# Where the early weight loads of the next expert stand in the gather queue of a mixture-of-experts layer

### What does this kernel compute?

```python
def _expert(x, Wg, Wu, Wd):
    return silu(x @ Wg.T) * (x @ Wu.T) @ Wd.T          # H = 1024, I = 2048
x = layernorm(x + attention(x))
shared = _expert(x, Wg_s, Wu_s, Wd_s)
scores, idx = top_k(sigmoid(x @ Wr.T + rb), 2)
cw = (one_hot(idx, 8) * scores[..., None]).sum(-2)
out = shared
for e in range(8):
    out = out + cw[..., e:e+1] * _expert(x, Wg[e], Wu[e], Wd[e])
x = layernorm(x + out)
```

### Which lines change?

Three things change in the order in which GpSimd issues. The early loads, which stood ahead of a block's own gathers (pair 0 of the next group in the second block, pairs 1 and 2 in the third), now stand between them: in the second block the next group's pair 0 after the block's pair 1, and its pair 1 after the block's pair 2; in the third block its pair 2 after the block's pair 1. In the last block the same places are taken by pairs 0 and 1 of the shared expert. Pair 4 is let go by a semaphore of its own (`s_d4`), which TensorE raises when the last 128 tokens of a block are through pair 4, and not when the whole down part is done. In the last phase the gathered results use other buffers: tiles 2, 3, 8 and 9 now go to `yc`, over the first half of `xb`, and need no wait for the shared expert's pair 0, and shared pairs 4 and 5 are issued one by one between the gathers of tiles 0, 1, 2 and 3.

```diff
+AHEAD = {(1, 1): [(2, 0)], (1, 2): [(2, 1)], (2, 1): [(1, 2)]}
...
+    xb0 = pos[0] - 4 * 8 * T // 2
...
-    yb = [sb(f"yb{q}", 4096, off=ring0 + 16384 * q) for q in range(4)]
+    yb = [sb(f"yb{q}", 4096, off=ring0 + 16384 * q) for q in range(2)]
+    yc = sb("yc", 4096, off=xb0)
...
-    YBUF = [0, 0, 1, 1, 0, 0, 2, 2, 3, 3, 4, 4, 0, 0, 1, 1]
+    YBUF = [0, 0, 5, 5, 1, 1, 0, 0, 5, 5, 2, 2, 1, 1, 0, 0]
 
     def yslot(f, k):
-        buf = ya if YBUF[f] == 0 else yb[YBUF[f] - 1]
+        buf = {0: ya, 5: yc}.get(YBUF[f]) or yb[YBUF[f] - 1]
...
+        s_d4 = sem("pair4_read")
...
-            if s >= 4:
+            if s == 4 and prev > 0:
+                gp.wait_ge(s_d4, prev)
+            elif s >= 4:
                 gp.wait_ge(s_dmm, d)
...
             for b in range(1, NBLK):
                 if b + 1 < NBLK:
                     gather_x(b + 1)
-                if b % 3 == 1 and b + 2 < NBLK:
-                    gather_pair(b + 2, 0)
-                if b % 3 == 2 and b + 1 < NBLK:
-                    for s in range(1, NSP):
-                        gather_pair(b + 1, s)
                 for s in range(0 if b % 3 else NSP, NPAIR):
                     gather_pair(b, s)
-            for s in range(4):
+                    for nb, ns in AHEAD.get((b % 3, s), ()):
+                        if b + nb < NBLK:
+                            gather_pair(b + nb, ns)
+                        else:
+                            pair_free(gp, NBLK + 1, ns)
+                            shared_pair(ns)
+            for s in range(2, 4):
                 pair_free(gp, NBLK + 1, s)
                 shared_pair(s)
...
-                elif YBUF[f] > 0:
+                elif YBUF[f] in (1, 2):
                     gp.wait_ge(s_umm, G_OF[NBLK] + 8 * YBUF[f])
...
             gather_y(0)
+            pair_free(gp, NBLK + 1, 4)
+            shared_pair(4)
             gather_y(1)
-            for s in range(4, NPAIR):
-                pair_free(gp, NBLK + 1, s)
-                shared_pair(s)
             gather_y(2)
+            pair_free(gp, NBLK + 1, 5)
+            shared_pair(5)
             gather_y(3)
...
-            def down_part(s, c, hst, ready):
+            def down_part(s, c, hst, ready, last=False):
...
+                if s == 4 and last:
+                    mm.then_inc(s_d4, 1)
```

More of the change, by code:

```diff
@@ L247, in build_program @@
         s_xg = [sem(f"xg{q}") for q in range(4)]
-        s_yg = [sem(f"yg{q}") for q in range(10)]
+        s_yg = [sem(f"yg{q}") for q in range(12)]
         s_sinit = sem("state_init")
@@ L817, in _ @@
                     for c in range(nsub(b)):
-                        down_part(s, c, HST, (lambda ki: G_OF[b] + ki + 1) if c == 0 else None)
+                        down_part(s, c, HST, (lambda ki: G_OF[b] + ki + 1) if c == 0 else None, c == nsub(b) - 1)
             te.wait_ge(s_x2ld, 16)
```

### What did one profiled run look like?

How to read it: one execution, slowest core, us unless ns; L and a number is a source line. 1 busy time by engine, 2 the same in 40 slices (tenths; PEclk the granted TensorE clock), 3 DMA queues, 4 the chain that set the end, 5 groups by cost and what they waited for, 6 DMA issues and landing times.

```text
span 1858.8 us, 34862 instructions; the slowest of 8 cores (1833.4 to 1858.8 us)
## 1 busy us (share of the span) xinstructions
PE 1672.8 (90%) x13024; PEld 1066.1 (57%) x13024; DVE 665.6 (36%) x1322; ACT 420.0 (23%) x907; POOL 246.2 (13%) x273
## 2 busy tenths in 40 slices
PE   5998998989799998898897998989979989996896
PEld 2444554545444446776675766767757667752342
DVE  2445777767635211211111111212111212213766
ACT  2233444535321111111111111112111111111100
POOL 2000000000000112112022022121220221112222
PEclk9999999989999999899999999999999989999898
DMA  9945111212395648569299297593993965699875
GB/s 159 182 71 92 58 58 58 76 40 84 70 198 93 113 117 168 103 128 178 53 165 183 50 181 138 104 185 71 172 172 56 190 133 108 122 208 231 268 228 172
DMA packets 61538, 243.33 MB, mean 131 GB/s; under 512 B 17536, under 2 KB 21760, under 8 KB 54976
## 3 DMA queue, kind: packets, MB, share of 16 engines
q0 software_dynamic: 41360, 169.67, 53.0%
q1 hardware_dynamic: 20016, 71.43, 10.8%
HBM read 713.41 MB, written 47.71 MB: 409 GB/s over the span
## 4 chain that ended last, share of the span: by engine, by line
PE 60%; DMA 26%; DVE 6%; issue 5%; ACT 1%; POOL 1%; another core or an unknown queue 1%; DVEq 0%; ACTq 0%; POOLq 0%; SPq 0%
PE PS L728 31%; PE PS L739 11%; DMA spare<-WALL,idxw 10%; DMA ring<-WALL,idxw 9%; PE PS L497 9%; PE PS L616 3%; DMA yb<-YS,idxy 2%; DMA wv<-WV 2%; PE PS L598 1%; DMA OUT<-xf 1%; PE PS L591 1%; DVE bst L1144 1%; PE PS L765 0%; DVE sst L1203 0%
## 5 line engine op out<-in xcount | busy, mean ns | idle before, releaser
L728 PE MATMUL PS<-xgt,ring 128*128 128x256 bf16 (+1 forms) x3776 | 373.6, 263 | 47.7 <-DMA ring<-WALL,idxw 30.9
L1255 DVE TENSOR_TENSOR hbuf<-sg,PS 128x256 bf16<-128x256 bf16 (+2 forms) x432 | 183.4, 426 | 613.3 <-PE PS L728 555.8
L739 PE MATMUL PS<-ring,hbuf 128*128 128x512 bf16 x1760 | 386.4, 380 | 4.5 <-DVE xf L1464 2.2
L728 PEld LDWEIGHTS PS<-xgt,ring 128*128 128x128 bf16 x3776 | 331.5, 101 | 88.0 <-issue 54.4
L956 ACT ACTIVATE sg<-PS 128x256 bf16<-128x256 f32 (+2 forms) x432 | 166.3, 388 | 697.9 <-PE PS L728 559.6
L739 PEld LDWEIGHTS PS<-ring,hbuf 128*128 128x128 bf16 x1760 | 172.1, 98 | 209.2 <-issue 8.5
L728 PE MATMUL PS<-xgt,spare 128*128 128x256 bf16 (+1 forms) x2112 | 216.8, 267 | 38.3 <-DMA spare<-WALL,idxw 32.3
L728 PE MATMUL PS<-xb,ring 128*128 128x512 bf16 x1024 | 224.9, 382 | 24.4 <-DVE hbuf L1255 23.2
L728 PEld LDWEIGHTS PS<-xgt,spare 128*128 128x128 bf16 x2112 | 190.7, 102 | 64.3 <-issue 42.7
L424 POOL DMA_INDIRECT ring<-WALL,idxw x105 | 104.1, 992 | 779.9 <-PE PS L728 378.6
L728 PEld LDWEIGHTS PS<-xb,ring 128*128 128x128 bf16 x1024 | 100.5, 99 | 147.5 <-issue 29.9
(11 more groups left out here) (212 smaller groups left out, 1196.1 us busy)
## 6 DMA issues: line engine op xcount, KB each, us to landing
ring<-WSH POOLq DMA_DIRECT2D x12, 2048.0 KB
YS<-xf SPq DMA_DIRECT2D x39, 512.0 KB
xf<-XR SPq DMA_DIRECT2D x16, 512.0 KB, 3.6
X1F<-xf SPq DMA_DIRECT2D x16, 512.0 KB, 2.7
xf<-X1F SPq DMA_DIRECT2D x16, 512.0 KB
OUT<-xf SPq DMA_DIRECT2D x16, 512.0 KB
xp<-XPW POOLq DMA_DIRECT2D x4, 1024.0 KB, 43.9
xb<-XW POOLq DMA_DIRECT2D x4, 1024.0 KB, 88.6
```

Source lines behind the costliest of these rows:

```text
L728: mm = te.matmul(bank(2 * up + c % 2, 0, n), pair_buf(seq, q)[:, up * 4096 + k * 512 + ii * 128:up * 4096 + k * 512 + (ii + 1) * 128], rhs ...
L739: mm = te.matmul(bank(4 + 2 * (c % 2) + oh), hbuf[:, ki * hst + c * 128:ki * hst + c * 128 + 128], ring[s][:, w0:w0 + 512], start=(ki == 0 ...
L1255: ve.tensor_tensor(hout, sg[:, (m % 2) * 512:(m % 2) * 512 + n], bank(2 + m % 2, 0, n), ALU.mult).then_inc(s_h, 1)
```

### How long did it take before?

| what | value |
|---|---|
| time, median of 3 runs | 1860.42 us (1857.04 to 1863.4) |
| the profiled execution | 1860.36 us, span 1858.8 us on core 7 (all cores 1833.4 to 1858.8) |
| busy, core 7 | PE 90%, PEld 57%, DVE 36%, ACT 23%, POOL 13% |
| mean granted TensorE clock, core 7 | 0.961 |
| PE waits for DMA spare<-WALL (line 728) | 32.3 us, 6 times, longest 7.5 |
| PE waits for DMA ring<-WALL (line 728) | 30.9 us, 7 times, longest 7.7 |
| PE waits for DVE hbuf (line 1255) | 26.2 us, 9 times, longest 18.2 |
| PE waits for ACT sg (line 956) | 12.5 us, 8 times, longest 3.8 |

### Did it help?

New time over old: 0.9668, so faster.

The changed kernel takes 1802.1 us against 1859.7 us, a ratio of 0.9668 with a 95% interval of 0.9616 to 0.9719. On another chip the same kernel gave 0.9606 (0.9554 to 0.9659).

What follows compares the result with a forecast made beforehand. TensorE was taken to be bound by DMA arriving late behind other loads in one queue. Savings of 36 us (routed phase) and 18 us (last phase) made 54 us, so 1806 us was expected, between 1780 and 1840.

Steps and rivals of the forecast that it cites:

- The reading of the stall: Routed phase: empty gathers wait behind early loads; afterwards second block starts near 986, third at 1017 instead of 1022.7, without stall.
- The size in the routed phase: Routed phase: the new places of the early loads save 6 us a group, 36 us for six groups.
- The release of pair 4: Routed phase: letting pair 4 go earlier gives next to nothing.
- the overlap: Routed phase: pair 3 fills the queue meanwhile, so pair 4's earlier release gives next to nothing.
- The last phase: Last phase: gathered results queue behind only shared pair 4, no longer pairs 4 and 5; 18 us back.
- The way to the other side: Routed phase: pairs taking 17.5 us delay every third block some 6 us, about 1878 us in all; chance of slower 0.04.

### Why the time came out as predicted, and which steps did not

**The main cause.** The kernel took 1802.1 us and not 1859.7 (ratio 0.9668), because most gathers that move nothing no longer stand behind early loads of the next expert's weights in one in-order queue. (Three blocks of 256, 128 and 256 tokens form a group and run mostly one expert, whose weights come in six pairs of slabs, 0 to 5; only the first block has to load them, and for the other two each pair's gather is empty but still waited for.) On one core the empty gather of pair 0 for the second block, issued at 951.8, came through after 41.1 us before; now the second block begins 42.2 us and not 51.6 after the first. With the new load order in the routed phase and nothing else the ratio was 0.9807, 36 us; with the early loads of the shared expert's pairs 0 and 1 added it was 0.9706. With only the last phase changed it was 0.9963 and with only the earlier release of pair 4 0.9968, both too small to be told from nothing by their intervals. The forecast was 1806 us.

**The reading of the stall: right.** The prediction said that the second and third block of each group wait for empty gathers behind three early loads, that after the change the second block would start at once and meet one stall at its pair 3, ended some 64 us after the first block's start, and that the third block would start clean. One detail was misread: pair 3 of the new expert was not among what the empty gather of pair 0 stood behind, as its last packet came at 945.7 and that gather was issued at 951.8; pairs 4, 5 and the early pair 0, with two token gathers, took the 45.8 us from 947.1 to 992.9, so some 15 us a pair still comes out. On the same core and group of the changed kernel pair 3 came 64.0 us after the first block's start; the third block came after 76.5 us (74.7 predicted, 80.4 before), and its first 144 matmuls took 15.9 us instead of 18.6. When the early pair 1 was moved one place further back, the stall moved from pair 3 to pair 4, and the ratio was 0.9553 (0.9463 to 0.9644), lower than with the change but with an interval that overlaps its own.

**The size in the routed phase: low, and right for the slowest core only.** Predicted were 36 us, 6 us in each of six groups. The prediction's own terms give more for the group that it worked out: the third block 5.7 us earlier and 2.7 us back in its first matmuls, 8.4 us; why it took 6 it does not say. That group gained 6.6 us, 3.9 and 2.7. In the mean of the eight cores a group went from 123.5 to 116.4 us, 7 us, and the first group, which the sum had left out, from 124 to 115 us: 52 us in all. The core that is the slowest now gained less: core 5 went from 955.4 to 918.8 us, 37 us. That the total was met within 4 us is in part luck: the time is that of the slowest core, and that it would gain 15 us less than the mean the prediction had not argued.

**The release of pair 4: wrong.** The change lets the buffer of pair 4 go in the middle of a block's down part instead of at its end. This was to be worth next to nothing, since pair 3 would fill the queue meanwhile. With the release undone and all else changed the time rose from 1791.6 to 1802.4 us on one chip, and the routed phase from 894 to 910 us. The step that failed is the overlap: pair 3 does not fill the queue until pair 4's bytes come. In the kernel with the late release pair 4 was issued 13.8 us after pair 3. Pair 3's last packet came 14.8 us after its issue, so the 15 us that the prediction counts for a pair was not far off; but pair 4's first packet came 3.0 us after its own issue. In 46 of 48 places the queue stood empty between the two, 1.9 us in the mean of all, and with the early release in none. The term left out is the time from a gather's issue to its first packet. It was lost once per group, and the stall at pair 3, which that queue sets, was 2.5 us longer.

**The last phase: right in size, wrong in its cause.** 18 us were predicted and 20 came: 205.6 to 185.1 us in the mean of the cores. The prediction gave them to the shared expert's pair 5 no longer standing ahead of the gather of tile 2. (The routed results are gathered back in tiles of 128 tokens, which VectorE adds up.) With both shared pairs, 4 and 5, put back ahead of tile 2 and nothing else the last phase stayed at 185.6 us. With the new issue order and buffers on the old routed phase it was 203.7 us: VectorE then waited 10.2 and 11.5 us for tiles 0 and 1, in the place of 7.9 us for tile 0 and 20.5 for tile 2. What the prediction left at nothing is the earlier loading of shared pairs 0 and 1: done inside the last routed block it takes 15 us off by itself (205.3 to 190.4 us). By the trace's packets, 1.7 MB of earlier loads still stood in the queue when the first result gather was issued before, and 1.1 MB with only these early loads undone; with them nothing was left, whether or not the rest of the change was there. The buffers, the issue order and the release of pair 4, without those early loads, take 9 (205.3 to 196.5 us); together they take 20. With the early loads in place the buffers and issue order are worth 3 us (190.4 to 187.3) and the release another 3 (187.3 to 184.5), each from one execution.

**The way to the other side.** The prediction said that a pair of 17.5 us in the fuller queue would make the kernel slower. On the same core the stall at pair 3 ended 76.9 us after the first load was issued, with five pairs and two token gathers in that time: under 15.4 us each. Before, six pairs and the token gathers took the 92.5 us from 929.4 to 1021.9, 15.4 us each as well. The changed order did not slow the loads.

**What stays open.** Why the cores, which do the same work, now differ by up to 54 us. From the second block's start to the third's takes between 27.6 us (core 0) and 35.1 us (core 5) in the mean of six groups, where before all cores lay between 29.8 and 31.8; the slowest cores change from one execution of the same kernel to the next (5, 3 and 7 in one; 5, 1 and 6 in another), so it is not the routing of their tokens alone. A pattern is there: in the two profiled executions of the changed kernel the two cores of each neighbouring pair (0 and 1, 2 and 3, 4 and 5, 6 and 7) ended 24 to 33 us apart, and before 4 to 11 us. The Trainium skill, "HBM Reference" (Specifications), says that the two cores of a domain share its bandwidth, about 358 GB/s for each when both stream. A pair of slabs is 4.2 MB of f32 in DRAM and its packets took 13.0 us in the mean where it ran alone before, so it is read at some 320 GB/s, an estimate from these packets. That neighbours take bandwidth from each other fits both, but it is not shown: no run here changed when a neighbour loads.

### What carries over to other kernels?

In an in-order queue a transfer that moves nothing costs what stands ahead of it; place speculative loads behind everything that the running stage will still wait for, also behind its empty entries, and let a buffer go as soon as its last reader is through if the queue could otherwise run dry. Whether it runs dry is decided by when the next transfer's first byte comes, here some 3 us after its issue, and not by when it is issued. Before reordering two items at the place of a wait, ask what fills the queue at that moment: here a reordering moved most of the wait to other items (the phase went from 205.6 to 203.7 us), and two loads issued one stage earlier took 15 us off it.

### What did the runs show of the hardware?

After a stall of 4.7 us the first 144 matmuls of a block ran at a granted clock of 0.85 and took 18.6 us; without one they ran at 1.00 and took 15.9 us. The loss behind the stall did not grow with its length: it was 2.7 us behind 4.7, and 2.1 us behind 9.5 (64 matmuls of 128x128 in 5.8 us, where they took 3.7 without a stall).

A gather that moves nothing came through 41.1 us after its issue with three pairs of 2 MB and two token gathers ahead of it, and 34.3 us in the changed kernel.

A gather of 2 MB into an empty queue has its first packet 1.7 to 3.2 us after its issue and its packets take 11 to 15 us. A release of the next buffer 7 us earlier was worth 2.5 us in each group; without it the queue stood empty for 1.9 us there.
